# State-space layer run in steps between the FFN chunks, with gate, gamma and beta folded into weights

**Trace summary.** One profiled execution on the slowest core, in us unless ns is written; L12 is line 12 of the kernel. 1 busy time (PEld: TensorE's weight loads), 2 busy tenths in 40 slices (PEclk: granted clock), 3 DMA queues, 4 the chain that ended last, 5 costly groups with the idle time before them and its releaser, 6 DMA issues.

```text
span 1082.3 us, 20070 instructions
## 1 busy us (share of the span) xinstructions
PE 894.5 (83%) x6656; PEld 522.9 (48%) x6656; DVE 691.2 (64%) x1573; ACT 519.0 (48%) x987; POOL 182.9 (17%) x173
## 2 busy tenths in 40 slices
PE   3976454997888999868769999999988678899996
PEld 1654232554556776444324334443433445577753
DVE  5577979555764444885757777777762758544456
ACT  5772213454434554225136766666665435255431
POOL 1011101003540002632010000000000036200074
PEclk8998666798999999979889999999999779899998
DMA  8425910000122442314221101100100012233343
GB/s 297 137 82 235 404 40 0 1 2 33 57 73 74 128 126 78 91 39 138 87 73 27 24 17 32 32 16 16 32 2 1 1 40 74 79 122 122 100 118 122
DMA packets 55914, 85.78 MB, mean 79 GB/s; under 512 B 7704, under 2 KB 44696, under 8 KB 55832
## 3 DMA queue, kind: packets, MB, share of 16 engines
q1 hardware_dynamic: 47296, 65.87, 18.8%
q0 software_dynamic: 6144, 16.79, 5.0%
q10 hardware_dynamic: 2400, 2.14, 0.6%
HBM read 39.88 MB, written 45.35 MB: 79 GB/s over the span
## 4 chain that ended last, share of the span: by engine, by line
PE 45%; issue 28%; DVE 11%; ACT 5%; POOL 5%; DMA 4%; SPq 1%; POOLq 0%; DVEq 0%; ACTq 0%
PE mid L599 7%; PE bank L1349 7%; PE ybank L1372 6%; PE mid L1305 5%; PE ybank L621 5%; PE mid L545 4%; ACT shared L1364 3%; POOL shared L1137 3%; PE bank L589 3%; PE ybank L562 2%; PE mid L610 2%; DVE x L1015 2%; POOL scratch_tokens L1129 1%; DMA shared<-scratch_operands 1%; DMA xTl<-scratch_operands 1%
## 5 line engine op out<-in xcount | busy, mean ns | idle before, releaser
L1314 DVE TENSOR_REDUCE mxs<-mid 128x1 f32<-128x768 f32 (+7 forms) x256 | 188.5, 756 | 73.1 <-PE mid L1307 69.2
L1364 ACT ACTIVATE shared<-bank 128x512 f32<-128x512 f32 (+3 forms) x384 | 173.0, 489 | 93.4 <-PE bank L1354 62.5
L1137 POOL DMA_INDIRECT shared<-scratch_outputs,shared x64 | 64.1, 1002 | 220.2 <-issue 122.9
L562 PE MATMUL ybank<-wh,shared 128*128 128x256 f16 (+1 forms) x384 | 72.2, 276 | 20.3 <-DVE shared L975 14.3
L1027 DVE SCALAR_TENSOR_TENSOR shared<-mid,shared 128x176 f32<-128x176 f32 x78 | 26.7, 342 | 93.7 <-ACT shared L767 93.7
L599 PE MATMUL mid<-wh,shared 128*128 x312 | 85.5, 322 | 0.0
L1120 POOL TENSOR_TENSOR rstd<-ve,mhalf 128x4 f32<-128x4 f32 x24 | 31.7, 1319 | 294.6 <-DVE ve L812 294.5
L1372 PE MATMUL ybank<-shared,hT 128*17 128x512 f32 (+3 forms) x768 | 79.3, 491 | 0.0
L750 ACT ACTIVATE shared<-mid 128x512 f32<-128x512 f32 (+1 forms) x48 | 28.5, 595 | 101.8 <-PE mid L545 101.8
L1129 POOL DMA_INDIRECT scratch_tokens<-stage,shared x64 | 65.2, 1018 | 52.1 <-DVE shared L904 34.6
L763 ACT COPY shared<-bank 128x512 f16<-128x512 f16 x78 | 45.6, 585 | 58.0 <-PE bank L589 57.8
(11 more groups left out here) (262 smaller groups left out, 2016.1 us busy)
## 6 DMA issues: line engine op xcount, KB each, us to landing
scratch_tokens<-stage SPq DMA_DIRECT2D x34, 512.0 KB, 5.2
stage<-in_w SPq DMA_DIRECT2D x20, 532.0 KB, 3.7
hT<-scratch_tokens SPq DMA_DIRECT2D x78, 128.0 KB, 2.1
scratch_outputs<-hT SPq DMA_DIRECT2D x78, 128.0 KB, 2.0
scratch_operands<-shared SPq DMA_DIRECT2D x48, 128.0 KB, 1.8
shared<-scratch_operands SPq DMA_DIRECT2D x16, 208.0 KB
x<-in_x ACTq DMA_DIRECT2D x4, 512.0 KB, 12.1
out_x<-x SPq DMA_DIRECT2D x4, 512.0 KB, 3.3
```

Of the source, the lines that this page charges most:

```text
L562: last = nc.tensor.matmul(ybank[:, t // 2, (t % 2) * D:(t % 2 + 1) * D], us[r_, q % 3, t * P:(t + 1) * P], ws[r_, O_SP + c * D:O_SP + (c + ...
L1137: nc.gpsimd.indirect_dma_start(got[:, g % 2, t, j, :], None, y_dram, bass.IndirectOffsetOnAxis(ap=gidx[:, j, g * GT + t:g * GT + t + 1], a ...
L1314: nc.vector.tensor_reduce(mxs[:, v:v + 1], flat[:, 0:(qt + 1) * P], AX.X, ALU.max).then_inc(mx_done, 1)
L1364: nc.scalar.activation(prob_t[:, s % 2, j, c0:512], bank[e % 2][:, c0:512], ACT.Exp, scale=1 / SS).then_inc(exp_done, 1)
```

**Timings so far.**

| | before |
|---|---|
| median of 3 runs | 1082.19 us (1080.19 to 1083.45) |
| profiled execution | 1084.34 us |
| its span | 1082.3 us |
| TensorE busy | 894.5 us (83%) |
| VectorE busy | 691.2 us (64%) |
| ScalarE busy | 519.0 us (48%) |
| GpSimd busy | 182.9 us (17%) |
| mean granted TensorE clock | 0.915 |

**Task.**

```python
x = x + 0.5 * ffn(layernorm(x))
x = x + state_space(layernorm(x))
x = x + 0.5 * ffn(layernorm(x))
x = x + 0.5 * moe(layernorm(x)); x = x + attention(layernorm(x)); x = x + 0.5 * moe(layernorm(x))

def ffn(x):                       # float16 in and out, 256 -> 1024 -> 256
    return gelu(x @ W0.T + bias0) @ W1.T + bias1

def state_space(x):               # B, T, D = 2, 1024, 256; 64 states
    g = sigmoid(gate)
    x_shift = (roll(x, -T // 2, axis=1) @ W_shift.T) * g + x * (1 - g)
    x_norm = normalise(x_shift) * ln_gamma + ln_beta
    k, v = x_norm @ W_key.T, x_norm @ W_value.T
    wkv = exp(-exp(time_first) * sigmoid(k)) * v
    states = scan(lambda s, w: s * exp(time_decay) + w, wkv)      # over T
    return states @ W_output
```

**Change tried.**

`pe_wkv` is cut into steps (turn in, shift, turn of z, k and v, carry, output), each placed behind a slice of an FFN chunk: the sequence b of the state-space layer runs inside FFN chunks 2 + 2b and 3 + 2b, and FFN chunk 4 (the second FFN's first) comes right after chunk 3. The hidden products use two banks in place of four, since the state-space steps take the others. g is multiplied into W_shift, 1 - g becomes a diagonal matrix whose product TensorE adds into the same bank, gamma is multiplied into W_key and W_value, and beta becomes a row added by a product with ones. x and z are turned in fp32 and split behind the turn. The sigmoid is one Tanh in place of Exp, add and reciprocal, with Exp(nu * tanh + nu) behind it. The first FFN's waits on weights are finer, x's first group is loaded on SyncE's queue ahead of the weights, and the 34 stores of zeros go out between the weight loads 8 to 20. The Fori loops of the front are unrolled. In the routed layers only semaphore counts change.

The core of the diff (lines removed with `pe_wkv`, `act_wkv` and `dve_wkv`, which are printed above, are left out):

```diff
+        def pe_ffn_turn(pe, p, dst):
+            pe.wait_ge(nf_done, p + 1)
+            if p:
+                pe.wait_ge(xTf_done, p)
+            out_ = dst.bitcast(F16).rearrange("p (k c) -> p k c", k=KD)
+            for t in range(GT):
+                for k in range(KD):
+                    last = nc.tensor.transpose(out_[:, k, t * P:(t + 1) * P], nf[p % 2][:, t, k * P:(k + 1) * P],
+                                               ident[:])
+            last.then_inc(fT_ready, 1)
...
+        def pe_ffn(pe, f, steps):
+            g = f % NG
+            pe.wait_ge(xTf_done, f + 1)
             def hidden(c):
+                if f == 0 and c % 4 == 0:
+                    pe.wait_ge(w_low, 1 + c // 4)
+                if c >= 2:
+                    pe.wait_ge(gelu_done, FC * f + c - 1)
                 for k in range(KD):
                     for i, ws in enumerate((wh, wl)):
-                        last = nc.tensor.matmul(bank[2 + c % 4], W(ws, O_W0 + k * FF + c * P, P),
+                        last = nc.tensor.matmul(bank[2 + c % 2], W(ws, O_W0 + (c * KD + k) * P, P),
                                                 xTh[:, k, tokens(g)], start=(k == 0 and i == 0),
                                                 stop=(k == KD - 1 and i == 1))
                 last.then_inc(h_ready, 1)
...
             def project(c):
                 pe.wait_ge(gelu_done, FC * f + c + 1)
-                if c == 0:
-                    pe.wait_ge(x_done, n + 1)
-                    pe.wait_ge(w_low, 5)
+                if c == 0 and f:
+                    if f <= NG:
+                        pe.wait_ge(fsum_done, f)
+                    else:
+                        pe.wait_ge(x_done, f - NG)
+                if f == 0 and c % 4 == 0:
+                    pe.wait_ge(w_low, 3 + c // 4)
...
+        def pe_bias_row(pe):
+            pe.wait_ge(w_in_done[0], 32)
+            for k in range(KD):
+                last = nc.tensor.matmul(bank[4][0:1, 0:KVW], small[:, S_BET + k:S_BET + k + 1], kv_w[:, k, :],
+                                        start=(k == 0), stop=(k == KD - 1))
+            last.then_inc(brow_ready, 1)
+        def pe_wkv_turn(pe, g, src, done, ready):
+            pe.wait_ge(done[0], done[1])
+            dst = pair[g % 2]
+            for t in range(GT):
+                for k in range(KD):
+                    last = nc.tensor.transpose(dst[:, k, t * P:(t + 1) * P], src[:, g % 2, t, k * P:(k + 1) * P],
+                                               ident32[:])
+            last.then_inc(ready, 1)
+        def pe_wkv_in(pe, g):
+            if g == 0:
+                pe.wait_ge(act_set, 5)
+                pe.wait_ge(xTf_done, NG)
+            elif g == 1:
+                pe.wait_ge(brow_done, 2)
+            elif g == 3:
+                pe.wait_ge(xTf_done, NG + 2)
+            pe_wkv_turn(pe, g, n32w, (wn_done, g + 1), wT_ready)
+        def pe_shift(pe, b, h):
+            j, g = h // 2, 2 * b + h // 2
+            if h == 0:
+                pe.wait_ge(xTwh_done, 2 * b + 2)
+                pe.wait_ge(xTwl_done, 2 * b + 2)
+                pe.wait_ge(diag_done, 2)
+            for i in range(2):
+                t = 2 * (h % 2) + i
+                dst = half_bank[h][:, i * D:(i + 1) * D]
+                for s, (xs, ws) in enumerate(((xTh, wh), (xTh, wl), (xTl, wh))):
                     for k in range(KD):
...
+                        nc.tensor.matmul(dst, xs[:, k, bass.ds((2 * b + 1 - j) * GW + t * P, P)],
+                                         W(ws, O_SH + k * D, D), start=(i == 0 and s == 0 and k == 0), stop=False,
+                                         skip_group_check=True)
+                for s, (xs, ws) in enumerate(((xTh, dgh), (xTh, dgl), (xTl, dgh))):
+                    for k in range(KD):
+                        last = nc.tensor.matmul(dst[:, k * P:(k + 1) * P], xs[:, k, tokens(g, t, P)], ws[:, k, :],
+                                                start=False, stop=(s == 2), skip_group_check=True)
+            last.then_inc(sh_ready, 1)
+        def pe_wkv_mid(pe, b, j):
+            pe_wkv_turn(pe, j, z, (zn_done, 4 * b + 2 * j + 2), zT_ready)
+        def pe_kv(pe, b, j):
+            q = 2 * b + j
+            pe.wait_ge(zTh_done, q + 1)
+            pe.wait_ge(zTl_done, q + 1)
+            at = NST * (1 - j)
+            for i, (ws, zs) in enumerate(((wh, zTh), (wh, zTl), (wl, zTh))):
+                for k in range(KD):
+                    nc.tensor.matmul(bank[j], W(ws, O_KV + k * KVW + at, 2 * NST), zs[:, j, k, :],
+                                     start=(i == 0 and k == 0), stop=False)
+            for i in range(2):
+                last = nc.tensor.matmul(bank[j], brow[0:1, i, at:at + 2 * NST], ones_r[0:1, :], start=False,
+                                        stop=(i == 1))
             last.then_inc(kv_ready, 1)
...
+        def pe_carry(pe, b):
+            pe.wait_ge(st_done, 2 * b + 1)
             pe.sem_inc(pe_carrier, 1)
...
+            nc.tensor.matmul(bank[0][NST:2 * NST, 0:1], ident32[0:NST, 0:NST], st32[0:NST, GW - 1:GW],
                              start=True, stop=True).then_inc(carry_ready, 1)
...
+        def pe_wkv_out(pe, b, j):
+            q = 2 * b + j
+            pe.wait_ge(sth_done, q + 1)
+            pe.wait_ge(stl_done, q + 1)
+            dst = pair[1 - j]
+            rows_ = slice(j * NST, (j + 1) * NST)
+            for t in range(GT):
+                for i, (ss, ws) in enumerate(((sth, wh), (sth, wl), (stl, wh))):
+                    last = nc.tensor.matmul(dst[:, t // 2, (t % 2) * D:(t % 2 + 1) * D],
+                                            ss[rows_, t * P:(t + 1) * P], ws[rows_, O_WO:O_WO + D],
+                                            start=(i == 0 and t % 2 == 0), stop=(i == 2), skip_group_check=True)
+            last.then_inc(wy_ready, 1)
...
+        def act_wkv_in(act, g):
+            act.wait_ge(wT_ready, g + 1)
+            nc.scalar.copy(xTh[:, :, tokens(g)], pair[g % 2]).then_inc(xTwh_done, 1)
+        def act_wkv_mid(act, b, j):
+            act.wait_ge(zT_ready, 2 * b + j + 1)
+            nc.scalar.copy(zTh[:, j, :, :], pair[j]).then_inc(zTh_done, 1)
+        def act_gates(act, b):
+            act.wait_ge(decay_done, 3)
             for j in range(2):
...
+                act.wait_ge(kv_ready, 2 * b + j + 1)
+                nc.scalar.activation(ka[j * NST:(j + 1) * NST, :], bank[j][NST * (1 - j):NST * (2 - j), :], ACT.Tanh,
+                                     scale=0.5 / WS).then_inc(tanh_done, 1)
+            act.wait_ge(tanh_done, 2 * b + 2)
+            nc.scalar.activation(ev[:], ka[:], ACT.Exp, bias=nu[:], scale=nu[:]).then_inc(ev_done, 1)
...
+        def dve_wkv_scale(dve, k, g):
+            if g >= 2:
+                dve.wait_ge(wT_ready, g - 1)
+            dve_front_scale(dve, k, g, n32w[:, g % 2, :, :], wn_done)
+        def dve_wkv_in_low(dve, g):
+            dve.wait_ge(xTwh_done, g + 1)
+            nc.vector.tensor_tensor(xTl[:, :, tokens(g)], pair[g % 2], xTh[:, :, tokens(g)],
+                                    ALU.subtract).then_inc(xTwl_done, 1)
+        def dve_z_moments(dve, b, h):
+            q = 4 * b + h
+            dve.wait_ge(sh_ready, q + 1)
+            for i in range(2):
+                last = nc.vector.bn_stats(zstat[:, h, i, :], half_bank[h][:, i * D:(i + 1) * D])
+            last.then_inc(zstat_done, 1)
+            dve.wait_ge(zstat_done, q + 1)
+            dve.sem_inc(wait_carrier, 1)
+            for i in range(2):
+                last = nc.vector.bn_aggr(zmv[:, h, i, :], zstat[:, h, i, :])
+            last.then_inc(zaggr_done, 1)
+            dve.wait_ge(zaggr_done, q + 1)
+            nc.vector.tensor_scalar(zve[:, h, :], zmv[:, h, :, 1], EPS * WS * WS, None, ALU.add).then_inc(zve_done, 1)
+        def dve_z_scale(dve, b, h):
+            q = 4 * b + h
+            dve.wait_ge(zrs_done, q + 1)
+            for i in range(2):
+                last = nc.vector.tensor_scalar(z[:, h // 2, 2 * (h % 2) + i, :], half_bank[h][:, i * D:(i + 1) * D],
+                                               zmv[:, h, i, 0:1], zrs[:, h, i:i + 1], ALU.subtract, ALU.mult)
+            last.then_inc(zn_done, 1)
+        def dve_z_low(dve, b, j):
+            dve.wait_ge(zTh_done, 2 * b + j + 1)
+            nc.vector.tensor_tensor(zTl[:, j, :, :], pair[j], zTh[:, j, :, :], ALU.subtract).then_inc(zTl_done, 1)
+        def dve_scan(dve, b):
+            q = 2 * b
+            dve.wait_ge(decay_done, 3)
+            dve.wait_ge(ev_done, b + 1)
+            for j in range(2):
+                rows_ = slice(j * NST, (j + 1) * NST)
+                nc.vector.tensor_tensor(wkv[rows_, :], bank[j][rows_, :], ev[rows_, :], ALU.mult).then_inc(wkv_done, 1)
+            dve.wait_ge(wkv_done, q + 2)
+            nc.vector.tensor_tensor_scan(st32[0:NST, :], decayw[0:NST, :], wkv[0:NST, :], 0.0, ALU.mult,
+                                         ALU.add).then_inc(st_done, 1)
```

(200 more changed lines are left out.)

636 lines of the change are left out of this document (271 added, 365 removed).

**Predicted.** TensorE was taken to bound the front, VectorE close behind: 181 us of work, 15 of start and some 16 of waits end it near 212 us, 64 sooner; the 806 us behind keep their instructions. Forecast 1,018 us, range 994 to 1,042.

**After the run.** Faster: a run takes 6.0% less time than it did.

| | before | after |
|---|---|---|
| median | 1082.18 us (1080.19 to 1083.45, 4 runs) | 1017.19 us (1015.24 to 1018.17, 4 runs) |
| ratio | 1 | 0.9399, 95% interval 0.9378 to 0.942 |
| span of the profiled execution | 1082.3 us | 1014.7 us |
| mean granted TensorE clock | 0.915 | 0.958 |
| last FFN product of the front starts | 276.1 us | 210.7 us |

The account below looks back on a forecast made before the run.

Parts of the forecast that it names:

- The serial chain of the state-space stretch leaves the path, and TensorE's work runs at full clock: State-space stretch, 106 us with TensorE at 0.64: FFN products fill between chain steps; the front's old work is 159 us at full clock.
- 168 us of full-clock work at a clock of 0.93 make 181 us: Front, before the first shared-expert product: TensorE's 159 us plus 9 us added, run at 0.93, take 181 us.
- 9 us are added by the diagonal products and the fp32 turns: Front: TensorE work the change adds, estimated at 9 us from shift products' half-width and 273 ns per fp32 turn.
- the work of the last stretch: Second FFN stretch of the front, without its first shared products: about 64 us of TensorE work at 0.93.
- 15 us before the first product and 16 us of waits: Front: 15 us of start, some 16 us of TensorE waits, above all FFN chunk 4's normalised group and Gelu's table reloads.
- VectorE's 186 us come down to about 150 us: Front: VectorE loses reciprocals, gamma and beta, skip products, sums and part of the splits, from 186 to near 150 us.
- That VectorE and TensorE lock onto each other: Pairs of FFN chunks: the risk that both engines, holding some 50 us each, wait on each other.
- The other side, that each step blocks TensorE and the clock stays low: Front: interleaved steps block in-order TensorE for late VectorE values, clock stays 0.64, about 1,090 us; slower given 0.03.

**Why the prediction held, and which of its terms were off.**

The main cause of the 65 us is the placement of the state-space steps between the FFN slices: with the same steps run on their own, between the fourth and the fifth FFN chunk, and the zero stores behind the weight loads, the kernel took 1062.65 us, and with them interleaved 1017.19 us. That is 45 of the 65 us. The prediction had this mechanism and 1,018 us; that it came within 1 us is partly luck, as two of its terms were off by 10 to 12 us each and cancelled.

- *The serial chain of the state-space stretch leaves the path, and TensorE's work runs at full clock.* Right. TensorE's busy time in the front went from 191 us at a clock of 0.81 to 169 us at 0.97. With the steps on their own a stretch of 104 us came back, TensorE busy 60 us at 0.66.
- *168 us of full-clock work at a clock of 0.93 make 181 us.* TensorE was busy 169.3 us, so the term was 12 us too long. Most of that is the clock: 0.93 was that of FFN stretches with waits of their own, and it came to 0.97. The rest is the work, by an estimate 169.3 x 0.97 = 164 us.
- *Of the 168 us, 9 us are added by the diagonal products and the fp32 turns.* Too much, by the counts of the two kernels. The diagonal products add about 5.3 us (96, one every 55 ns). The fp32 turns add nothing: 64 of them, eight in some 1.07 us, replace 128 float16 turns, eight in 0.61 us, so about 9 us replace 10. The products for k and v, which the prediction left out, fell from 48 to 32 with the bias rows counted in, at 0.22 us some 3.5 us less. That makes about 1 us in place of 9. In the other direction, the work of the last stretch was read as 64 us where the profile of the kernel before leaves 66 (191 - 69 - 56).
- *15 us before the first product and 16 us of waits.* This term failed in size. TensorE is not busy 41.4 us (210.7 - 169.3): 11.4 us before its first instruction and 30 us behind, where the sum had 31 in all, so 10 us too few. The wait it named above all, for the group of chunk 4, is 1.4 us; the turns of chunks 4 to 7 together wait 9.1 us, and the hidden products 4.7 us for Gelu. It missed one of 6.6 us in chunk 1, where VectorE does the state-space layer's first normalisation ahead of what TensorE wants next. With the 12 us too many of the term before, the front was put at 212 us and ended near 211.
- *VectorE's 186 us come down to about 150 us.* It was 154.3 us.
- *That VectorE and TensorE lock onto each other.* In part supported. Adding 7.5 us of VectorE work, Exp, add and reciprocal in place of Tanh, made the interleaved kernel 13 to 16 us slower, 12.8 us in the profiled front; but that work stands ahead of a ScalarE step, so the run shows what a longer chain through ScalarE costs, not that VectorE's load as such sets the pace. With 4.5 us of busy time taken from TensorE, by leaving out the diagonal products, the front became 2.0 us shorter and 2.5 us turned into waits; the kernel's time fell by 2 to 4 us, with overlapping intervals.
- *What the folded weights, the fp32 turns and the Tanh bring.* The prediction gave them no gain of their own. They and the other parts, the finer start and the unrolled loops among them, are worth about 19 us without the interleaving (1081.74 us to 1062.65 us on the same chip). By the profiles of these two kernels VectorE starts the sum of FFN chunk 3 at 85.4 us and not at 92.0, the way from there to the first Gelu of chunk 4 takes 104.6 us and not 108.6, and the way from that Gelu to the last FFN product 64.1 us and not 75.5. Which part of the change earns which was not tried. In the serial stretch itself VectorE's work fell from 89 to 63 us, and this bought only those 4 us: VectorE's own waiting there rose from 20 to 42 us, above all for ScalarE (3.1 us before, 17.5 us now) and for GpSimd's roots of z (no such wait before, 6.5 us now).
- *The other side, that each step blocks TensorE and the clock stays low.* It did not happen in this kernel, but its mechanism is real: with the reciprocal back, one wait of 5.3 us left the next products at half clock (one every 0.43 us in place of 0.22), and the clock over the 9 us from 97 to 106 us was 0.63 in place of 1.00.

**What to carry to other kernels.**

A serial chain beside an engine-bound stage is worth cutting into steps and laying between that stage's slices; here making the chain's operations cheaper shortened it hardly at all (about 25 us less VectorE work, 2 to 4 us less time), as VectorE then waited for the chain's other engines. Count what every in-order engine has behind a step's wait: here ScalarE's wait for a reciprocal held up the Gelus, and 7.5 us of added work cost 12.8 us in the front, about half as waiting and half as TensorE's products at a lower clock. And when loads and bulk stores share a queue, look at how densely the loads are wanted: with three stores between two loads ScalarE stood only 3.3 us for weights in the interleaved kernel's whole front, but where ten loads were wanted in two chunks, moving the stores behind the loads saved 16 to 17.5 us.

**What the runs showed of the hardware.**

- ScalarE ran Tanh right after Gelu without a table load, loaded one (1.28 us) for the Exp behind it and another for the next Gelu. "ScalarE: Activation LUTs" of the Trainium skill (section "What ACT_TABLE_LOAD costs") states 1283 ns for a load; the traces have 1283 ns. The section adds a drain of about 1380 ns to each switch of tables; here the load started 0.03 us behind the Exp and the Gelu 0.01 us behind the load, so no such gap shows.
- Eight fp32 turns of 128 x 128 took 1.04 to 1.09 us at full clock in the changed kernel and 1.92 to 1.97 us at the lower clock, in the kernel with the steps on their own; eight float16 turns took 0.61 us at full clock and 1.03 us at the lower one. So a turn in fp32 costs less than two in float16, and one fp32 turn replaces the turns of a high and a low half.
